# A DLRM tower: the last pair of looked-up tables summed in two halves, grams between them, and six diagonal reads a tile

## The chip, the cores and the metric

One NeuronCore of a Trainium2 chip runs the kernel. The metric is the device time of one execution in microseconds (us), and the median of several runs is what counts.

## The reference

For a batch of 512 items there are 26 tables, of 1,000 to 125,000 rows of 128 numbers, and one dense vector of 128 for each item. The 26 looked-up rows and the dense vector make 27 vectors. All pairs of them are multiplied (a dot product for each of 351 pairs), and these numbers and the dense vector, which comes in twice, go through three layers:

```python
e = jnp.stack([tbl_0[ids[:, 0]], ..., tbl_25[ids[:, 25]]], axis=1)
all_vecs = jnp.concatenate([dense_proj[:, None, :], e], axis=1)            # 512 x 27 x 128
interactions = jnp.einsum('bnd,bmd->bnm', all_vecs, all_vecs)
rows, cols = np.triu_indices(27, k=1)
z = jnp.concatenate([dense_proj, interactions[:, rows, cols]], axis=1)
h = jnp.concatenate([z, dense_proj], axis=1)                               # 512 x 607
h = jnp.maximum(h @ W_top1 + b_top1, 0.0)                                  # 607 x 512
h = jnp.maximum(h @ W_top2 + b_top2, 0.0)                                  # 512 x 256
y = h @ W_top3                                                             # 256 x 1
```

All of it is float32.

## The kernel before

The batch is cut into 4 tiles of 128 items. Everything before the layers serves to fill XT, which holds for each item its 27 vectors with the 128 features on the partitions. A vector's place in XT is its slot.

Twelve small tables (`PAIRS`, six pairs) don't go through a gather. Each is padded to 1,024 rows and loaded whole (`raw`, 128 partitions x 8 chunks x 128). ACT rounds it to a high part (`high_part`), DVE subtracts to get the low part (`low_part`), and DVE compares the ids, spread over all partitions, with the row numbers: this makes one-hot matrices, 8 chunks a pair, one instruction for a chunk of both tables (`hot_half`, L352). `pair` (L486) multiplies: for each chunk four matmuls, high and low part of two tables, each with 512 columns, one for each item of the batch. They sum in two banks of PSUM, which change with the pair (`PAIR_BANKS`). ACT empties both banks into XT (`empty_pair`), 512 columns a table. Here two chunk halves of a pair are `("pair", i, 0)` and `("pair", i, 1)`.

For the first pair the ids come by a shorter way: a row of 512 ids is loaded to one partition, cast to the type of matmuls (L367 on DVE, L431 on ACT), and spread over 128 partitions by a matmul with ones (L580), and both results are cast back (L369, L433). Ahead of and behind these two matmuls stand 12 and 8 transposes of the identity as a warm-up (`WARM`, L576, L583).

The other 14 tables are gathered by GpSimd, one indirect DMA for 128 rows of one table, 14 a tile and 56 in all (L292). They and the dense vector fill `vecs`, of which there are two, by turns of tiles. `rows` (L502) transposes them in groups of up to four slots on TensorE. A tile has four groups with 4, 4, 4 and 3 slots; the first holds the dense vector and 3 gathered ones. ACT or DVE copies a group into XT (L306), and the dense vector into dT as well (L305). A group (t, b), such as 3_1, is group b of tile t. `("rows", t, b)` waits until its gathers have landed.

`gram` (L523) makes the products: for two items at a time a matmul of their 54 columns of XT (27 slots each) by 52 (slots 1 to 26), so that 64 matmuls (128 instructions, as one of float32 is two) serve a tile, in four parts of 16. ACT and DVE copy each part to GT (L316). SyncE writes GT of a tile to DRAM in 4 DMAs (`save`, L232) and reads it back as Z (L266), laid out for layer one: of every row n of the 28 saved the columns m > n in nine blocks (`BLOCKS`), each of up to 3 columns and of a height that covers the triangle. Z has 3 x 128 rows; `w1_rows` puts the rows of W_top1 in the same order on the host, with a row of zeros for what isn't wanted.

Layers one, two and three (`one` L544, `two` L560, `three` L570) run tile by tile, with `relu` by ACT and DVE. The dense rows of W_top1 are added once (L401), as the dense vector comes in twice. 

The order is written by hand. `program()` is one list of steps; each engine walks it and does what is its own, so the order on TensorE, DVE and ACT follows from it. SyncE has an order of its own: loads, then `save(0)`, `save(1)`, the blocks of tile 0 and 1, then `save(2)` and so on. GpSimd's is the order of tiles and groups. `ROW_ENGINE` gives the copies of groups to ACT as long as DVE has one-hots to make, and then by turns to both. The step list ends, before the change:

```python
steps += gram[0] + gram[1] + rows[2][2:] + gram[2] + rows[3][:2]
steps += one[0] + rows[3][2:3] + two[0] + one[1] + three[0] + rows[3][3:] + gram[3]
steps += two[1] + one[2] + three[1] + two[2] + three[2] + one[3] + two[3] + three[3]
```

Of the kernel before, what the change touches and what calls it, by code (L numbers as in the profile page):

```python
# [4 lines left out]
P = 128  # L5
BATCH, D = 512, 128
# [17 lines left out]
WARM = (12, 8)  # L24
# [23 lines left out]
PAIR_BANKS = [(0, 1), (2, 3)]  # L48
ROW_BANKS = [4, 5]
# [13 lines left out]
HEIGHTS = [26, 24, 20, 18, 14, 11, 8, 5, 2]  # L63
BLOCKS = []
for _n, _rows in enumerate(HEIGHTS):
    _top = NCOL - KT * _n
    _low = max(_top - KT + 1, 1)
    BLOCKS.append((_low - 1, _top - _low + 1, _rows, sum(HEIGHTS[:_n])))


def program():
    rows = {t: [("rows", t, b) for b in range(len(turns(t)))] for t in range(TILES)}
    after_pair = {0: rows[0][:1], 1: rows[0][1:3], 2: rows[0][3:] + rows[1][:1], 3: rows[1][1:2], 4: rows[1][2:],
                  5: rows[2][:2]}
    steps = [("start",)]
    for i in range(NP):
        steps += [("pair", i, 0)]
        if i + 1 < NP:
            steps += [("high", i + 1), ("low", i + 1), ("hot", i + 1, 0)]
        steps += [("pair", i, 1)]  # L80
        if i + 1 < NP:
            steps += [("hot", i + 1, 1)]
        steps += after_pair[i][:1] + [("pairout", i)] + after_pair[i][1:]
    steps += [("add",)]
# [4 lines left out]
    steps += gram[0] + gram[1] + rows[2][2:] + gram[2] + rows[3][:2]  # L89
    steps += one[0] + rows[3][2:3] + two[0] + one[1] + three[0] + rows[3][3:] + gram[3]  # L90
    steps += two[1] + one[2] + three[1] + two[2] + three[2] + one[3] + two[3] + three[3]
# [5 lines left out]
OH_END = PROGRAM.index(("pair", NP - 1, 1))  # L97
# [15 lines left out]
def evacuated(q):  # L113

    return ("dve", "act")[q % 2], q // 2 + 1

# [6 lines left out]
def dlrm_tower(nc, dense, ids, hot_ids, hot_tables, tables, w1, b1, w2, b2, w3, scratch, out):  # L123
    ctx = ExitStack()
    with ctx:  # L125
# [11 lines left out]
        GT = sb("GT", [P, 2, TWO * NCOL, GROUPS])  # L137
# [7 lines left out]
        ids_r = sb("ids_r", [64, BATCH], F32R)  # L145
        ones = sb("ones", [64, P], F32R)
# [4 lines left out]
        hot = sb("hot", [P, CH, 2, BATCH], F32R)  # L151
        w1_sb = sb("w1_sb", [P, KT, H1])
# [12 lines left out]
        ones_set = sem("ones_set")  # L165
        ids_round = [sem(f"ids_round{s}") for s in range(2)]
# [19 lines left out]
        pair_out = sem("pair_out")  # L186
        turned = sem("turned")
# [22 lines left out]
        def _(sp):  # L210
# [15 lines left out]
            def save(t):  # L226
# [31 lines left out]
            sp.wait_ge(pads_set, 1)  # L258
            save(0)
            save(1)  # L260
            for t in range(TILES):
                if t >= 2:
                    save(t)
                sp.wait_ge(saved[t], 16 * QUAD)
                for col, cols, height, at in BLOCKS:
                    sp.dma_start(  # L266
                        Z[at:at + height, t, :, 0:cols, :].rearrange("p j k g -> p j (k g)"),
                        scratch[t].rearrange("j n c -> n j c")[0:height, :, col * GROUPS:(col + cols) * GROUPS],
                    ).then_inc(z_in[t], 16)
# [38 lines left out]

        def empty_gram(eng, name, copy, t, k):
# [26 lines left out]
        def _(dve):  # L336
# [54 lines left out]
            for step in PROGRAM:  # L391
# [12 lines left out]
                if kind == "rows":  # L404
                    empty_rows(dve, "dve", copy, *at)
# [235 lines left out]
```

## Time and profile before

| | us |
|---|---|
| median of 3 runs | 110.48 (109.75 to 110.64) |
| the profiled execution | 108.75 |
| its span, first to last instruction | 107.0 |
| TensorE busy in it | 96.2 |
| VectorE (DVE) busy | 64.3 |
| ScalarE (ACT) busy | 41.7 |
| GpSimd (POOL) busy | 59.5 |

The profile is of one execution. All starts below are us from the start of its span. PE stands for TensorE's matmuls, PEld for its weight loads, SPq for SyncE's queue of DMA issues. A busy time of matmuls holds the drain of the last one, so a stream of n matmuls is best measured from the first start to the next stream's start.

### The profile page before, as it was taken

What the parts mean: (1) busy time and instruction counts of PE and PEld (TensorE: products, weight loads), DVE (VectorE), ACT (ScalarE), POOL (GpSimd) and SP (SyncE); (2) the same over time, 40 slices, a digit from 0 to 9 for tenths busy, and PEclk for the clock granted to TensorE, in tenths of its full rate; (3) what the DMA queues carried; (4) which work ended last, traced back from release to release, by engine and by line L of the source; (5) the groups of instructions that cost most, each with busy time, mean ns of one, the idle gap of its engine ahead of it and who ended that gap; (6) DMA issues with size and microseconds to landing.
All of it is one profiled execution on the core that took longest, in us unless ns stands there. A gap on an engine that the chain in (4) does not pass through costs nothing.

```text
span 107.0 us, 2411 instructions
## 1 busy us (share of the span) xinstructions
PE 96.2 (90%) x994; PEld 84.7 (79%) x994; DVE 64.3 (60%) x104; ACT 41.7 (39%) x59; POOL 59.5 (56%) x63
## 2 busy tenths in 40 slices
PE   3999999999999999999994998955999799987972
PEld 3787887888888888888883997945999699976961
DVE  5299999999999899999605244250152242123131
ACT  1590707906926926917408324212202211200200
POOL 2777777787777777787777777777730000000000
PEclk9999999999999999999999999999999999999998
DMA  2999999879779579982111135655632003220000
GB/s 49 240 376 391 388 305 221 348 182 313 251 192 342 205 173 353 380 255 55 49 49 49 49 90 175 187 139 120 165 104 49 5 6 90 67 56 3 0 6 0
DMA packets 9192, 17.32 MB, mean 162 GB/s; under 512 B 4374, under 2 KB 5018, under 8 KB 9180
## 3 DMA queue, kind: packets, MB, share of 16 engines
q1 hardware_dynamic: 7098, 12.95, 39.0%
q0 software_dynamic: 1792, 3.67, 12.3%
q10 hardware_dynamic: 290, 0.53, 1.4%
q8 instruction: 8, 0.13, 0.5%
q14 instruction: 4, 0.03, 0.1%
HBM read 15.65 MB, written 1.49 MB: 160 GB/s over the span
## 4 chain that ended last, share of the span: by engine, by line
PE 69%; DVE 12%; POOL 8%; issue 5%; DMA 4%; POOLq 1%
PE bank_ps L486 34%; PE bank_ps L544 13%; PE bank_ps L560 7%; POOL vecs L292 7%; DVE hot L363 5%; PE bank_ps L502 5%; DMA vecs<-tbl,idx 4%; PE bank_ps L523 3%; PE bank_ps L576 3%; DVE low L378 2%; DVE low L359 2%; PE bank_ps L570 2%; POOLq L125 1%; DVE h2T L384 1%; PE bank_ps L580 1%
## 5 line engine op out<-in xcount | busy, mean ns | idle before, releaser
L292 POOL DMA_INDIRECT vecs<-tbl,idx x56 | 58.7, 1049 | 18.1 <-issue 16.5
L486 PE MATMUL bank_ps<-hot,high 128*128 128x512 f32 x96 | 31.1, 408 | 0.2 <-DVE hot L352 0.2
L486 PE MATMUL bank_ps<-hot,low 128*128 128x512 f32 x96 | 30.4, 401 | 0.0
L419 ACT ACTIVATE XT<-bank_ps 128x512 f32<-128x512 f32 (+1 forms) x24 | 20.3, 969 | 20.9 <-PE bank_ps L502 16.5
L352 DVE TENSOR_SCALAR hot<-hot_id,row 128x1024 fp32r<-128x1024 int32 x40 | 27.2, 748 | 0.0
L486 PEld LDWEIGHTS bank_ps<-hot,low 128*128 128x128 f32 x96 | 18.6, 194 | 4.1
L486 PEld LDWEIGHTS bank_ps<-hot,high 128*128 128x128 f32 x96 | 18.3, 196 | 4.2 <-DVE hot L352 0.5
L523 PE MATMUL bank_ps<-XT 128*54 128x52 f32 x512 | 13.4, 213 | 2.9 <-ACT XT L419 2.2
L523 PEld LDWEIGHTS bank_ps<-XT 128*54 128x54 f32 x512 | 13.1, 130 | 3.5 <-issue 1.8
L419 ACT ACTIVATE high<-raw 128x1024 fp32r<-128x1024 f32 (+1 forms) x14 | 12.5, 944 | 3.3 <-DMA raw<-hot_tables 3.3
L544 PE MATMUL bank_ps<-Z,w_sb 128*128 128x128 f32 x96 | 13.4, 276 | 0.0
L544 PEld LDWEIGHTS bank_ps<-Z,w_sb 128*128 128x128 f32 x96 | 12.0, 192 | 0.1
L359 DVE TENSOR_TENSOR low<-raw,high 128x1024 fp32r<-128x1024 f32 x10 | 11.7, 1213 | 0.5 <-ACT high L419 0.5
L384 DVE TENSOR_SCALAR h1T<-bank_ps,b_sb 128x128 f32<-128x128 f32 x8 | 2.8, 351 | 13.4 <-PE bank_ps L544 13.4
L316 DVE COPY GT<-bank_ps 128x416 f32<-128x416 f32 x8 | 4.7, 592 | 9.7 <-PE bank_ps L523 9.7
L502 PE MATMUL bank_ps<-ident,vecs 128*128 128x128 f32 x60 | 8.5, 275 | 2.2 <-DMA vecs<-tbl,idx 2.2
L447 ACT ACTIVATE h1T<-bank_ps,b_sb 128x128 f32<-128x128 f32 x8 | 2.9, 367 | 17.8 <-PE bank_ps L544 17.8
L502 PEld LDWEIGHTS bank_ps<-ident,vecs 128*128 128x128 f32 x60 | 6.9, 140 | 3.4 <-issue 2.4
L419 ACT ACTIVATE GT<-bank_ps 128x416 f32<-128x416 f32 x8 | 4.1, 517 | 11.2 <-PE bank_ps L523 11.2
L560 PE MATMUL bank_ps<-h1T,w_sb 128*128 128x128 f32 x64 | 8.0, 278 | 0.5 <-issue 0.5
L560 PEld LDWEIGHTS bank_ps<-h1T,w_sb 128*128 128x128 f32 x64 | 7.5, 192 | 0.7 <-issue 0.7
L384 DVE TENSOR_SCALAR h2T<-bank_ps,b_sb 128x128 f32<-128x128 f32 x8 | 2.4, 346 | 6.9 <-PE bank_ps L560 6.9
(33 smaller groups left out, 46.5 us busy)
## 6 DMA issues: line engine op xcount, KB each, us to landing
raw<-hot_tables SPq DMA_DIRECT2D x10, 512.0 KB, 7.1
hot_id<-hot_ids SPq DMA_DIRECT2D x5, 512.0 KB, 5.1
scratch<-GT SPq DMA_DIRECT2D x16, 91.0 KB
vecs<-tbl,idx POOLq DMA_INDIRECT x56, 4.6
w_sb<-w SPq DMA_DIRECT2D x1, 768.0 KB, 7.4
raw<-hot_tables ACTq DMA_DIRECT2D x2, 256.0 KB, 3.8
raw<-hot_tables SPq DMA_DIRECT2D x2, 256.0 KB, 4.6
w1d_sb<-w SPq DMA_DIRECT2D x1, 512.0 KB, 9.9
```

Source lines behind the costliest of these rows:

```text
L292: pool.indirect_dma_start(vecs[:, t % 2, slot - BASE, :], None, tables[f], bass.IndirectOffsetOnAxis(ap=idx[:, t, f:f + 1], axis=0),).then ...
L316: copy(GT[:, t % 2, :, GK * k:GK * (k + 1)], gram_bank(q)).then_inc(pulled[name], 1)
L352: dve.tensor_scalar(hot[:, c, :, first * P:], hot_id[:, i % 2, :, first * P:], row[:, c:c + 1], None, ALU.is_equal).then_inc(hot_set, 1)
L359: dve.tensor_tensor(low[:, i % 2, s], raw[:, n % RAWS], high[:, i % 2, s].bitcast(F32), ALU.subtract).then_inc(low_set, 1)
L363: dve.tensor_scalar(hot[:, c], hot_id[:, 0], row[:, c:c + 1], None, ALU.is_equal).then_inc(hot_set, 1)
L384: return dve.tensor_scalar(o, i, bias, 0.0, ALU.add, ALU.max)
L419: return nc.scalar.activation(o, i, ACT.Copy)
L486: mm = nc.tensor.matmul(bank[PAIR_BANKS[i % 2][s]][:, first:, :].rearrange("p t b -> p (t b)"), part[:, i % 2, s, c, :], hot[:, c, s, firs ...
L502: mm = nc.tensor.transpose(bank[ROW_BANKS[n % 2]][:, i, :], vecs[:, t % 2, slot - BASE, :], ident[:])
L523: mm = nc.tensor.matmul(gram_bank(q)[64 * i:64 * i + TWO * NVEC, :, g], XT[:, t, b:b + TWO, :].rearrange("p b s -> p (b s)"), XT[:, t, b:b ...
L544: mm = nc.tensor.matmul(bank[H1_BANKS[u % 2]][:, 0, :], weights[:, u * P:(u + 1) * P], moving, start=i == 0, stop=i == len(tiles) - 1)
L560: mm = nc.tensor.matmul(bank[H2_BANK][:, c, :], w2_sb[:, u, c * P:(c + 1) * P], h1T[:, at % 2, u, :], start=u == 0, stop=u == UC - 1)
```

## The change

Six things are changed.

- The last pair (pair 5) isn't summed by `pair` but by `last(h, chunks)`: half h is tiles 2h and 2h+1, with 256 columns a matmul, and has banks of its own (`LAST_BANKS`). Half 0 is summed whole. Of half 1 four chunks are summed ahead of the grams of tiles 0 and 1, and four behind them. ACT and DVE empty one table each (`empty_last`).
- Grams wait for their own half of the last pair alone (`last_out`), and all their matmuls have 54 columns for 52, as slot 0 is taken in.
- The order behind pair 4 is new.
- The ids of the first pair are cast into a cleared 128-partition row of `hot` (a new DVE memset of 128x1024), and the spreading matmuls have 128 rows. DVE's memsets of two banks and of Z go behind its cast of the ids.
- The warm-up is 8 and 8 matmuls of ones by ones, where it was 12 and 8 transposes of the identity. It waits for `ones_set` alone.
- Z is read along the diagonals of the matrix of products: a step of one row down is 28 columns (`STEP`) on, so that one DMA reads the same distance s = m - n (modulo 27) for all rows. Six DMAs a tile, where there were nine. SyncE's order is save 0, save 1, fetch 0, fetch 1, save 2, fetch 2, save 3, fetch 3, as before.

```diff
-WARM = (12, 8)
+WARM = (8, 8)
+LAST_BANKS = [PAIR_BANKS[(NP - 1) % 2], PAIR_BANKS[NP % 2]]
...
-HEIGHTS = [26, 24, 20, 18, 14, 11, 8, 5, 2]
...
+STEP = NVEC + 1
+Block = namedtuple("Block", "row rows s cols at kt")
+BLOCKS = [Block(0, NCOL, 1 + KT * b, KT, NCOL * b, 0) for b in range(4)]
+BLOCKS += [Block(0, P - 4 * NCOL, 13, 2, 4 * NCOL, 0), Block(P - 4 * NCOL, 5 * NCOL - P, 13, 1, 4 * NCOL, 2)]
...
-    steps += gram[0] + gram[1] + rows[2][2:] + gram[2] + rows[3][:2]
...
+    steps += [("last", 0, range(CH))] + rows[2][:1] + [("lastout", 0)] + rows[2][1:2] + [("last", 1, range(HALF))]
+    steps += gram[0] + gram[1] + [("last", 1, range(HALF, CH))] + rows[2][2:] + [("lastout", 1), ("add",)] + rows[3][:1]
+    steps += gram[2] + one[0] + rows[3][1:2] + two[0] + one[1] + rows[3][2:] + three[0]
+    steps += gram[3] + two[1] + one[2] + three[1] + two[2] + three[2] + one[3] + two[3] + three[3]
...
+        def empty_last(eng, name, copy, h):
+            s = ("act", "dve").index(name)
+            eng.wait_ge(last_summed, h + 1)
+            tiles = slice(2 * h, 2 * (h + 1))
+            copy(XT[:, tiles, :, SLOT_OF[PAIRS[-1][0][s]]], bank[LAST_BANKS[h][s]][:, tiles, :]).then_inc(last_out[h], 1)
...
-            for n in GRAM_BANKS[1:]:
-                dve.memset(bank[n][:], 0.0).then_inc(gram_cleared, 1)
-            dve.memset(Z[96:128, :, :, KT - 1, :], 0.0).then_inc(pads_set, 1)
+            dve.memset(ids_r.bitcast(F32), 0.0).then_inc(ids_cleared, 1)
...
-                copy(ids_r[0:1, :], ids_i[0:1, :]).then_inc(ids_round[0], 1)
+                dve.wait_ge(ids_cleared, 1)
+                copy(ids_r[0:1, 0, :], ids_i[0:1, :]).then_inc(ids_round[0], 1)
+                for n in GRAM_BANKS[1:]:
+                    dve.memset(bank[n][:], 0.0).then_inc(gram_cleared, 1)
+                dve.memset(Z[96:128, :, :, KT - 1, :], 0.0).then_inc(pads_set, 1)
...
+            def last(h, chunks):
+                i = NP - 1
+                tiles = slice(2 * h, 2 * (h + 1))
+                if chunks[0] == 0:
+                    pe.wait_ge(pair_out, 2 * (i - 1 + h))
+                for c in chunks:
+                    if h == 0:
+                        pe.wait_ge(hot_set, CH * i + c + 1)
+                    for part in (high, low):
+                        for s in range(2):
...
+                            mm = nc.tensor.matmul(
+                                bank[LAST_BANKS[h][s]][:, tiles, :].rearrange("p t b -> p (t b)"),
+                                part[:, i % 2, s, c, :], hot[:, c, s, 2 * h * P:2 * (h + 1) * P],
...
-                    pe.wait_ge(pair_out, 2 * sum(first <= t for _, first in PAIRS))
+                    pe.wait_ge(pair_out, 2 * (NP - 1))
+                    pe.wait_ge(last_out[half_of(t)], 2)
...
-                                              XT[:, t, b:b + TWO, 1:NVEC], start=True, stop=True)
+                                              XT[:, t, b:b + TWO, :], start=True, stop=True)
...
-            pe.wait_ge(ident_set, 2)
+            pe.wait_ge(ones_set, 1)
             for _ in range(WARM[0]):
-                nc.tensor.transpose(bank[PAIR_BANKS[0][0]][:, 0, :], ident[:], ident[:])
-            pe.wait_ge(ones_set, 1)
+                nc.tensor.matmul(bank[PAIR_BANKS[0][0]][:, 0, :], ones[:], ones[:], start=True, stop=True)
```

What the new list does to the engines is shown by their instructions in order. This is TensorE before, behind pair 4's transposes: the last two rows of matmuls of pair 5, then the groups (`ident,vecs`), grams (`XT`) and layer one (`dT`, `Z`). A row is a line, an operation, what is written from what, its size, and how many follow each other.

```order
L486 MATMUL bank_ps<-hot,high 128x512 x2
L486 MATMUL bank_ps<-hot,low 128x512 x2
L502 MATMUL bank_ps<-ident,vecs 128x128 x8
L523 MATMUL bank_ps<-XT 54x52 x128
L502 MATMUL bank_ps<-ident,vecs 128x128 x7
L523 MATMUL bank_ps<-XT 54x52 x64
L502 MATMUL bank_ps<-ident,vecs 128x128 x8
L544 MATMUL bank_ps<-dT,w1d_sb 128x128
```

TensorE now, at the grams of tiles 0 and 1. Both sides of them have matmuls of `last`, whose columns are 256; this shows the end of the first four chunks of half 1 and the start of its other four.

```order
L531 MATMUL bank_ps<-hot,high 128x256 x2
L531 MATMUL bank_ps<-hot,low 128x256 x2
L568 MATMUL bank_ps<-XT 54x54 [waits taken_act,gram_cleared,last_out0,pair_out]
L568 MATMUL bank_ps<-XT 54x54 x47
L568 MATMUL bank_ps<-XT 54x54 [waits pulled_dve]
```

The grams have moved between the two parts of half 1, and they wait for `last_out0`, the copies of half 0, and of `pair_out` for pair 4 only.

TensorE now, a little further on: the end of half 1, the groups 2_2, 2_3 and 3_0 in a row, and gram 2, with the semaphores that each waits for.

```order
L531 MATMUL bank_ps<-hot,low 128x256 x2
L547 MATMUL bank_ps<-ident,vecs 128x128 [waits gathered2_2,taken_act]
L547 MATMUL bank_ps<-ident,vecs 128x128 x3
L547 MATMUL bank_ps<-ident,vecs 128x128 [waits gathered2_3,taken_act]
L547 MATMUL bank_ps<-ident,vecs 128x128 x2
L547 MATMUL bank_ps<-ident,vecs 128x128 [waits gathered3_0,dense_in3,taken_dve]
L547 MATMUL bank_ps<-ident,vecs 128x128 x3
L568 MATMUL bank_ps<-XT 54x54 [waits taken_dve,taken_act,pulled_act,last_out1,pair_out]
```

Group 3_0 has moved from behind gram 2 to ahead of it, and 3_1 from ahead of layer one of tile 0 to behind it.

DVE before, from its second instruction to the first one-hots.

```order
L340 CAST row<-row_i 128x8 [waits row_set]
L342 MEMSET bank_ps 128x512 x2
L343 MEMSET Z 32x16x32
L367 CAST ids_r<-ids_y 1x512 [waits first_ids_in0,row_set]
L369 CAST hot_id<-bank_ps 128x512 [waits ids_spread]
L363 TENSOR_SCALAR hot<-hot_id,row 128x1024 [waits hot_id_set]
```

DVE now, the same stretch.

```order
L359 CAST row<-row_i 128x8 [waits row_set]
L360 MEMSET hot 128x1024
L385 CAST hot<-ids_y 1x512 [waits ids_cleared,first_ids_in0,row_set]
L387 MEMSET bank_ps 128x512 x2
L388 MEMSET Z 32x16x32
L390 CAST hot_id<-bank_ps 128x512 [waits ids_spread]
L380 TENSOR_SCALAR hot<-hot_id,row 128x1024 [waits hot_id_set]
```

The three memsets went behind the cast of the ids, and one of 128x1024 came in ahead of it.

## Rows read from the trace of the kernel before

**Rows 1.** The page, part 4: shares of the chain of work that ended last.
```profile
PE 69%; DVE 12%; POOL 8%; issue 5%; DMA 4%; POOLq 1%
```

**Rows 2.** Timeline 0 to 17: start, us, engine, line, out<-in, count, [idle before].
```profile
1.28 1.02 DVE L342 MEMSET bank_ps<- 128x512 f32 x2
...
2.98 0.41 DVE L367 CAST ids_r<-ids_y 1x512 fp32r<-1x512 int32 x1
...
3.46 0.63 ACT L419 ACTIVATE ids_r<-ids_y 1x512 fp32r<-1x512 int32 x1
...
4.38 0.79 PE L580 MATMUL bank_ps<-ids_r,ones 1*128 1x512 f32 x2
...
6.77 2.08 PE L486 MATMUL bank_ps<-hot,high 128*128 128x512 f32 x4
...
10.35 0.81 PE L486 MATMUL bank_ps<-hot,high 128*128 128x512 f32 x2
...
16.84 0.73 PE L486 MATMUL bank_ps<-hot,high 128*128 128x512 f32 x2 [0.24 <-DVE hot L352]
```

**Rows 3.** Timeline 47 to 66, the last pair and the first grams.
```profile
47.27 5.39 DVE L352 TENSOR_SCALAR hot<-hot_id,row 128x1024 fp32r<-128x1024 int32 x8
...
48.91 0.70 PE L486 MATMUL bank_ps<-hot,high 128*128 128x512 f32 x2
...
56.30 1.04 PE L502 MATMUL bank_ps<-ident,vecs 128*128 128x128 f32 x8
56.50 2.71 ACT L419 ACTIVATE XT<-bank_ps 128x512 f32<-128x512 f32 x3 [4.37 <-PE bank_ps L486]
...
58.85 6.61 PE L523 MATMUL bank_ps<-XT 128*54 128x52 f32 x256 [1.51 <-ACT XT L419]
```

**Rows 4.** Busy time by stretch (stretch, us, busy of each engine, PEclk, DMA, GB/s).
```profile
7.00:17.00 10.00, 9.76 (x38) 7.73 (x38) 10.00 (x15) 3.51 (x6) 7.97 (x7) 1.00 1.02 338
...
64.00:74.00 10.00, 7.08 (x204) 6.49 (x198) 3.36 (x6) 2.56 (x6) 7.56 (x9) 1.00 0.59 159
```

**Rows 5.** Timeline 65 to 75, around gram 2 and layer one.
```profile
66.09 1.59 SPq L232 DMA_DIRECT2D scratch<-GT  x4
67.06 3.41 PE L523 MATMUL bank_ps<-XT 128*54 128x52 f32 x128 [0.69 <-ACT XT L419]
67.73 6.98 SPq L266 DMA_DIRECT2D Z<-scratch  x18
73.30 0.63 PE L502 MATMUL bank_ps<-ident,vecs 128*128 128x128 f32 x4 [2.24 <-DMA vecs<-tbl,idx]
73.96 0.67 ACT L419 ACTIVATE XT<-bank_ps 128x512 f32<-128x512 f32 x1 [2.64 <-PE bank_ps L502]
```

**Rows 6.** The chain that ended last, from 68.75 to 88.3: start, us, what.
```profile
68.75 4.41 DMA vecs<-tbl,idx
...
73.92 3.71 PE bank_ps L544 x32
77.63 0.44 PE bank_ps L502 x4
78.07 1.79 PE bank_ps L560 x16
79.85 3.57 PE bank_ps L544 x32
...
84.20 0.69 issue
84.89 3.41 PE bank_ps L523 x128
```

**Rows 7.** Gathers: issues on POOL, and median landing of seven issued from 48.46.
```profile
51.11 1.02 POOL L292 DMA_INDIRECT vecs<-tbl,idx  x1 [0.30 <-issue]
...
77.49 0.94 POOL L292 DMA_INDIRECT vecs<-tbl,idx  x1 [0.30 <-issue]
...
vecs<-tbl,idx POOLq DMA_INDIRECT x7, 2.6
```

More of the change, by code:

```diff
@@ L2 @@
 from concourse import mybir
+from collections import namedtuple
 from contextlib import ExitStack
@@ L96 @@
 ROWS = [s for s in PROGRAM if s[0] == "rows"]
-OH_END = PROGRAM.index(("pair", NP - 1, 1))
+OH_END = PROGRAM.index(("last", 1, range(HALF, CH)))
 TILE_ORDER = [s[1] for s in PROGRAM if s[0] == "two"]
@@ L115, in evacuated, with half_of @@
     return ("dve", "act")[q % 2], q // 2 + 1
+def half_of(t):
+    return t * 2 // TILES
 def relu_done(t, u):
@@ L151, in dlrm_tower @@
         hot = sb("hot", [P, CH, 2, BATCH], F32R)
+        ids_r = hot[:, CH - 1]
         w1_sb = sb("w1_sb", [P, KT, H1])
@@ L186, in dlrm_tower @@
         pair_out = sem("pair_out")
+        last_summed = sem("last_summed")
+        last_out = [sem(f"last_out{h}") for h in range(2)]
         turned = sem("turned")
@@ L403, in _ @@
                     dve.wait_ge(w3_in, 32)
+                if kind == "lastout":
+                    empty_last(dve, "dve", copy, *at)
                 if kind == "rows":
@@ L462, in _ @@
                     act.wait_ge(w3_in, 32)
+                if kind == "lastout":
+                    empty_last(act, "act", copy, *at)
                 if kind == "rows":
@@ L572, in three @@
                 mm.then_inc(y_summed, 1)
-            pe.wait_ge(ident_set, 2)
+            pe.wait_ge(ones_set, 1)
             for _ in range(WARM[0]):
-                nc.tensor.transpose(bank[PAIR_BANKS[0][0]][:, 0, :], ident[:], ident[:])
-            pe.wait_ge(ones_set, 1)
+                nc.tensor.matmul(bank[PAIR_BANKS[0][0]][:, 0, :], ones[:], ones[:], start=True, stop=True)
             for s in range(2):
                 pe.wait_ge(ids_round[s], 1)
-                nc.tensor.matmul(bank[SPREAD_BANKS[s]][:].rearrange("p t b -> p (t b)"), ones[32 * s:32 * s + 1, :],
-                                 ids_r[32 * s:32 * s + 1, :], start=True, stop=True).then_inc(ids_spread, 1)
+                nc.tensor.matmul(bank[SPREAD_BANKS[s]][:].rearrange("p t b -> p (t b)"), ones[:], ids_r[:, s, :],
+                                 start=True, stop=True).then_inc(ids_spread, 1)
+            pe.wait_ge(ident_set, 2)
             for _ in range(WARM[1]):
-                nc.tensor.transpose(bank[PAIR_BANKS[0][0]][:, 0, :], ident[:], ident[:])
-            work = {"pair": pair, "rows": rows, "gram": gram, "one": one, "two": two, "three": three}
+                nc.tensor.matmul(bank[PAIR_BANKS[0][0]][:, 0, :], ones[:], ones[:], start=True, stop=True)
+            work = {"pair": pair, "last": last, "rows": rows, "gram": gram, "one": one, "two": two, "three": three}
             for step in PROGRAM:
@@ L600, in w1_rows @@
     rows = np.full((P, KT + 2), zero)
-    for col, cols, height, at in BLOCKS:
-        for kt in range(cols):
-            m = col + kt + 1
-            for n in range(min(m, height)):
-                rows[at + n, kt] = pair(n, m)
+    for block in BLOCKS:
+        for n in range(block.row, block.row + block.rows):
+            for kt in range(block.cols):
+                m = n + block.s + kt
+                if m < NVEC:
+                    rows[block.at + n - block.row, block.kt + kt] = pair(n, m)
+                elif 2 * (block.s + kt) < STEP:
+                    rows[block.at + n - block.row, block.kt + kt] = pair(n + 1, m - NVEC)
     rows[:, KT] = np.arange(D)
```

69 lines of the change are left out of this document (34 added, 35 removed).

## The prediction

> **What bounds the kernel now.** I read the chain of waits first [rows 1]: 69% of the span is TensorE, 12% VectorE, 8% GpSimd and 4% DMA of the gathers. So TensorE sets the time nearly throughout, and what can be won is its late start and the places where it stands still. The timeline shows these.
>
> The start: DVE casts the first ids at 2.98, the two spread matmuls run from 4.38 to 5.17, and what DVE and ACT cast of them feeds the one-hots. Pair 1's first matmul starts at 16.84 after 0.24 us of waiting for DVE's one-hot [rows 2]. PE had finished pair 0 by then, although its first eight matmuls took from 6.77 to 10.35, 0.45 us each, against 0.23 later (32 from 48.91 to 56.30). 512 columns are 0.43 us at 1.2 GHz and 0.21 at 2.4, so those eight ran at the lower level, while the granted clock is printed as 1.00 for that stretch [rows 2, 3, 4]. The start is bound by DVE and not by a slow PE.
>
> From pair 1 to pair 5 PE has no gap. The last pair starts at 48.91. DVE makes its eight one-hots from 47.27 to 52.66, 0.67 us each, and PE needs 0.91 us for a chunk. Then come 8 transposes and a wait of 1.51 us until ACT has emptied the pair's banks (ACT's stretch from 56.50 to 59.21), and the grams of tiles 0 and 1 from 58.85 [rows 3]. Then follow 0.69 us of waiting ahead of gram 2, 2.24 us for the gather of tile 3's second group [rows 5], and 0.69 us ahead of gram 3 (84.20 to 84.89). From gram 3's end at 88.30 it is 18.7 us to the span's end at 107.0, in a chain of layers whose order the change leaves alone [rows 6].
>
> **The change, part by part.** I walk TensorE through the new order with durations of the old rows.
>
> *Start.* PE no longer waits for the identity, its warm-up is 8 matmuls for 12 transposes, and DVE's memsets of two banks and of Z stand behind the cast of the ids. A memset of 128x1024 is new ahead of it: two of 512 columns took 1.02 us, so it costs about 1.0 and takes the place of those. DVE's cast may come 0 to 0.5 us earlier, but the second spread matmul needs ACT's cast, which ended at 4.09 (3.46 + 0.63) and doesn't move [rows 2]. The spread can then end 0.2 to 0.3 us earlier. I take 0.3 us, with 0.6 and -0.2 as ends (the latter if DVE's moved memsets, 1.5 us from 3.4 at the latest, end behind the spread). A warm-up that lifts the clock shortens pair 0 on PE by up to 8 x 0.22 = 1.8 us. I cost that at nothing, as DVE's one-hots and low parts cover it and set the start of pair 1.
>
> *The last pair's sum for tiles 0 and 1.* 32 matmuls of 256 columns. No row has this width with this type. The nearest is layer one: a weight load of 128 columns and a pass over 128 for each instruction, 3.57 us for 32, 0.112 each [rows 6]. Bounds: 0.107, half the time of 512 columns at 2.4 GHz, and 0.23, the price of 512, if the width didn't matter. I take 0.114, so 3.65 us, and both halves together 7.3 us, as now. But PE now eats a chunk in 0.46 us and DVE makes one in 0.67. PE starts at 48.6, the last one-hot comes at 52.35 (52.66 - 0.3), and the sum ends at 52.8: a new wait of 0.6 us.
>
> *The wait ahead of the grams.* The transposes of tile 2's first group (0.44 for 4 [rows 6]) end at 53.25. The second group needs gather 34, counted from 0, issued at 51.11. Gathers of this stretch took 2.6 us to land [rows 7], so it comes at 53.7, and the group ends at 54.15. Four chunks of the sum for tiles 2 and 3, 16 x 0.114, run to 56.0. Behind them hide ACT's copies: dT and XT of the first group (0.3 + 0.67 [rows 5]) and 256 columns of the pair, half of the 1.0 it has for 512 (2.71 less 0.67, by two [rows 3]), ready at 54.8. Gram 0 starts at 56.0, 2.85 us earlier than now; grams 0 and 1 take 6.6 us to 62.6; the other four chunks end at 64.4.
>
> *Grams of 54 columns for 52.* 256 instructions took 6.61 us, 25.8 ns each [rows 3]. In proportion to the columns it is 0.25 us more for two tiles and 0.5 for four; the other end is 0. I take half. The Trainium skill, "TensorEngine Tiling (Array Packing)", section "Instruction Overhead", says that a matmul of one column costs as much as one of 60. By that rule the term is 0 and the total 0.25 us better. The row has one width only and can't tell the two apart.
>
> *Three transposed groups in a row, then gram 2.* The groups 2_2 and 2_3 (tile 2, its third and fourth, as the order names them) end at 65.2. Group 3_0 waits for gather 44, which was issued eleven gathers ahead of the last, 77.49 - 11 x 1.25 = 63.75 [rows 7]. The ends for its landing are 2.6 and 4.4 us, the latter the landing of gather 48 among the saves and fetches [rows 6]. Those come some 3 us earlier now and meet it. I take 2.9: landed at 66.65, the group done at 67.1, gram 2 from 67.2. So the 2.85 us of lead are eaten again, and gram 2 starts where it does now, 67.06 [rows 5]. The gain is what comes behind it: layer one of tile 0 (3.71) now runs from 73.9, and in the new order from 70.6 to 74.3, with no group and no wait of 2.24 us between. Z of tile 0 must be there at 70.6. Save 1 stood at 66.09 and the fetches were issued from 67.73, 18 in 6.98 us [rows 5]. Save 1 can start at 63.3 now and six fetches are issued in 2.3 us, so Z is on its way by 67.5 and lands before 70. If it didn't, layer one would be late by as much.
>
> *Six DMAs a tile for nine.* Z lands 1.2 us sooner. No wait for it stands in the old trace, so this pays only by making the order above possible.
>
> *To gram 3.* Group 3_1 (gather 48 had landed at 73.16) ends at 74.75, layer two of tile 0 takes 1.8 to 76.55, layer one of tile 1 3.6 to 80.15, the groups 3_2 and 3_3 0.44 and three quarters of that, to 80.9; the last gather, 55, is issued at 77.49 and lands at 80.1 [rows 6, 7]. Layer three runs while ACT copies the last three vectors (0.6, from 0.67 for four [rows 5]), so gram 3 starts at 81.5, and 81.7 with the wider grams. Now it is 84.89: 3.2 us earlier. Its own width costs 0.06, which leaves 3.1.
>
> Sum: 3.1 us off the span of 107.0, so 103.9, and off the profiled execution's 108.75, so 105.65. The median of the runs shown, 110.48, lies 1.7 us above that execution. I take the difference off the median: **107.4 us**. GpSimd's queue of gathers bounds the gain, as no edit touches it: gram 3 can't start before gather 55 has landed, been transposed and been copied, 80.1 + 0.33 + 0.6 = 81.0. More than 3.9 us isn't to be had.
>
> **Rivals.**
> - *The gathers are later.* With 4.4 us for gather 44, group 3_0 ends at 68.6 and all behind it is 1.5 us later: a gain of 1.6, 108.9. For it: saves and fetches run at that time, and gather 48 was slow among them. Against it: the 2.6 us of the stretch before.
> - *All the way to the floor*: a faster start, grams that cost nothing more, gathers at 2.6: 3.9 us, 106.6.
> - *Weight loads come out from behind 256 columns.* At 0.16 us instead of 0.114 (between the bounds of 0.107 and 0.23) 64 of them cost 2.9 us more, and nearly nothing is won: 110.3. Against it: layer one hides a load of 128 columns behind as much time.
> - *The clock falls, and the kernel is slower.* Ahead of gram 2 PE has nothing but 11 transposes and a wait, from 64.4 to 67.2, 2.8 us. In the old trace such a stretch, from gram 2's end at 70.5 to 73.9, 3.4 us, passed at a granted clock of 1.00 [rows 4, 5]. The fall decides if the new stretch gets clearly longer, and with gather 44 at 4.4 us it is 4.3. Then gram 2 and layer one (3.4 + 3.7 us) take twice as long: 7.1 us against the 1.6 that are left of the gain, 5.5 slower, 116.0. The Trainium skill, "TensorE: Matmul & The Clock Gate", section "Part 4: PE-mode transpose", says that transposes don't bring the full clock. The 20 transposes of the old warm-up agree: eight matmuls behind them ran at the lower level.
>
> **How the numbers follow.** Chances: forecast 0.56, late gathers 0.17, floor 0.08, exposed loads 0.12, clock 0.07. A measurement of this kernel can tell about 1%, 1.1 us, from no change. Faster by more than that are the first three, 0.81; within it the exposed loads, 0.12; slower the clock, 0.07. The range is 105.9 (the floor, less the scatter of a median of runs that lie 0.9 apart) to 109.7, between late gathers and exposed loads; it leaves out the clock and most of the exposed loads.
>
> **What would show it.** Right: gram 0 near 56.0 without waiting for ACT; a new PE wait of some 0.6 us for one-hots ahead of 52.8; a PE wait for vecs ahead of gram 2 at about 67; no such wait ahead of layer one; gram 3 near 81.7; a tail of 18.7 us. Wrong: 256-column matmuls at over 0.13 us each; a granted clock below 1.00 between 64 and 75; layer one waiting for Z; pair 1 starting at 16.8 or later.

## The result, and the profile after

The changed kernel takes 105.78 us in the median of 4 runs (105.74 to 105.92), the kernel before 110.12 beside it (108.50 to 110.64). The ratio is 0.9695, with a 95% interval of 0.9599 to 0.9791; it counts only executions within 1.5% of the fastest of their kernel, and the two medians themselves stand at 0.9606. The profiled execution takes 105.74, its span is 103.9; before they were 108.75 and 107.0.

The timeline of the changed kernel's start, the rows that answer to [rows 2]:

```profile
1.05 1.97 PE L621 MATMUL bank_ps<-ones 128*128 128x128 f32 x8 [1.05 <-DVE ones L357]
...
1.33 0.91 DVE L360 MEMSET hot<- 128x1024 f32 x1 [0.15 <-issue]
...
2.32 1.28 ACT L442 ACT_TABLE_LOAD   x1 [2.32 <-DVE hot L360]
2.38 0.41 DVE L385 CAST hot<-ids_y 1x512 fp32r<-1x512 int32 x1
...
3.62 0.63 ACT L442 ACTIVATE hot<-ids_y 1x512 fp32r<-1x512 int32 x1
...
4.29 0.80 PE L624 MATMUL bank_ps<-hot,ones 128*128 128x512 f32 x1 [0.66 <-ACT hot L442]
...
6.66 2.08 PE L512 MATMUL bank_ps<-hot,high 128*128 128x512 f32 x4
...
10.24 1.05 PE L512 MATMUL bank_ps<-hot,high 128*128 128x512 f32 x2
...
16.73 0.73 PE L512 MATMUL bank_ps<-hot,high 128*128 128x512 f32 x2
```

DVE's cast came 0.6 us earlier, but ACT's came 0.16 later: its table load now stands behind DVE's memset of `hot`, for which ACT waits. Pair 1 starts at 16.73, 0.11 us earlier than at 16.84. The first eight matmuls take from 6.66 to 10.24, 0.45 us each, as before: the new warm-up didn't lift the clock any sooner.

The timeline from the last pair to gram 3, for [rows 3] and [rows 5]:

```profile
47.16 5.39 DVE L369 TENSOR_SCALAR hot<-hot_id,row 128x1024 fp32r<-128x1024 int32 x8
...
48.80 0.48 PE L531 MATMUL bank_ps<-hot,high 128*128 128x256 f32 x2
...
51.28 0.51 PE L531 MATMUL bank_ps<-hot,high 128*128 128x256 f32 x2
...
53.19 1.12 PE L547 MATMUL bank_ps<-ident,vecs 128*128 128x128 f32 x8
...
56.14 6.61 PE L568 MATMUL bank_ps<-XT 128*54 128x54 f32 x256
...
62.68 0.50 PE L531 MATMUL bank_ps<-hot,high 128*128 128x256 f32 x2
...
64.69 0.93 PE L547 MATMUL bank_ps<-ident,vecs 128*128 128x128 f32 x7
65.09 5.99 SPq L269 DMA_DIRECT2D Z<-scratch  x12
...
66.76 0.63 PE L547 MATMUL bank_ps<-ident,vecs 128*128 128x128 f32 x4 [1.14 <-DMA vecs<-tbl,idx]
67.32 3.41 PE L568 MATMUL bank_ps<-XT 128*54 128x54 f32 x128
...
81.86 3.41 PE L568 MATMUL bank_ps<-XT 128*54 128x54 f32 x128 [0.35 <-ACT XT L442]
```

The 1.51 us of waiting ahead of the grams are gone and gram 0 starts 2.7 us earlier. Gram 2 starts where it did (67.06 before): its group waits for gather 44. Behind it no wait is left ahead of layer one. Gram 3 starts at 81.86 and not at 84.89, 3.03 us earlier, and from there to the end it is 22.0 us, where it was 22.1.

The chain that ended last, from the gather on (start, us, what). Before, it held the gather 48 that PE waited for [rows 6]. Now it goes back through GpSimd's queue of gathers to the first:

```profile
63.65 2.98 DMA vecs<-tbl,idx
66.63 0.14 issue
66.76 0.63 PE bank_ps L547 x4
67.39 3.34 PE bank_ps L568 x128
70.73 3.77 PE bank_ps L589 x32
74.50 0.44 PE bank_ps L547 x4
...
80.30 0.78 PE bank_ps L547 x7
```

And its shares on the page (part 4), beside [rows 1]: GpSimd has come from 8% to 46%.

```profile
POOL 46%; PE 31%; issue 14%; DMA 5%; DVE 1%; ACT 1%; POOLq 0%
```

### The profile page after: what moved, and what is told of

Its sections match the earlier page's. It is cut to its first block, busy times and chain, and to the rows that moved or that the text cites. A ratio compares the mean times of both kernels' runs of the same rounds, so it can differ in the third digit from the quotient of the medians.

```text
span 103.9 us, 2459 instructions
## 1 busy us (share of the span) xinstructions
PE 96.9 (93%) x1022; PEld 86.8 (83%) x1022; DVE 65.6 (63%) x105; ACT 41.8 (40%) x61; POOL 59.5 (57%) x63
## 4 chain that ended last, share of the span: by engine, by line
POOL 46%; PE 31%; issue 14%; DMA 5%; DVE 1%; ACT 1%; POOLq 0%
POOL vecs L305 46%; PE bank_ps L589 14%; PE bank_ps L605 7%; PE bank_ps L568 6%; DMA vecs<-tbl,idx 3%; PE bank_ps L615 2%; PE bank_ps L547 2%; DMA idx<-ids 2%; DVE h2T L405 1%; ACT XT L442 1%; DVE ids_y L409 0%; POOLq L125 0%
## 5 line engine op out<-in xcount | busy, mean ns | idle before, releaser
L442 ACT ACTIVATE XT<-bank_ps 128x512 f32<-128x512 f32 (+2 forms) x25 | 19.9, 919 | 16.3 <-PE bank_ps L547 16.3
L512 PE MATMUL bank_ps<-hot,high 128*128 128x512 f32 x80 | 26.3, 415 | 0.0
L512 PE MATMUL bank_ps<-hot,low 128*128 128x512 f32 x80 | 25.6, 405 | 0.0
L512 PEld LDWEIGHTS bank_ps<-hot,low 128*128 128x128 f32 x80 | 15.9, 199 | 3.5
L512 PEld LDWEIGHTS bank_ps<-hot,high 128*128 128x128 f32 x80 | 15.4, 198 | 3.3 <-DVE hot L380 0.3
L568 PE MATMUL bank_ps<-XT 128*54 128x54 f32 x512 | 13.4, 214 | 0.4 <-ACT XT L442 0.4
L335 DVE COPY GT<-bank_ps 128x432 f32<-128x432 f32 x8 | 4.9, 608 | 9.2 <-PE bank_ps L568 9.2
L442 ACT ACTIVATE GT<-bank_ps 128x432 f32<-128x432 f32 x8 | 4.2, 530 | 12.3 <-PE bank_ps L568 9.4
```

Source lines behind the costliest of these rows:

```text
L335: copy(GT[:, t % 2, :, GK * k:GK * (k + 1)], gram_bank(q)).then_inc(pulled[name], 1)
L442: return nc.scalar.activation(o, i, ACT.Copy)
L512: mm = nc.tensor.matmul(bank[PAIR_BANKS[i % 2][s]][:, first:, :].rearrange("p t b -> p (t b)"), part[:, i % 2, s, c, :], hot[:, c, s, firs ...
L568: mm = nc.tensor.matmul(gram_bank(q)[64 * i:64 * i + TWO * NVEC, :, g], XT[:, t, b:b + TWO, :].rearrange("p b s -> p (b s)"), XT[:, t, b:b ...
```

## The experiments

Four kernels undo or move one part of the changed kernel. Their spans are compared with that of its own profile, 103.9, and with those of its four executions, 103.9 to 104.1: it wasn't run again beside them. The kernel before was, and where its mean clock was 0.99 or more its spans were 106.1 to 107.4.

**The start of the kernel before.** Old warm-up, old spread with one row of ones, memsets ahead of the cast:

```diff
-WARM = (8, 8)
+WARM = (12, 8)
...
-                nc.tensor.matmul(bank[PAIR_BANKS[0][0]][:, 0, :], ones[:], ones[:], start=True, stop=True)
+                nc.tensor.transpose(bank[PAIR_BANKS[0][0]][:, 0, :], ident[:], ident[:])
...
-                nc.tensor.matmul(bank[SPREAD_BANKS[s]][:].rearrange("p t b -> p (t b)"), ones[:], ids_r[:, s, :],
+                nc.tensor.matmul(bank[SPREAD_BANKS[s]][:].rearrange("p t b -> p (t b)"), ones[32 * s:32 * s + 1, :],
```

> The changed kernel with the start of the one before: 12 and 8 transposes of the identity as warm-up, a spread by one row of ones, and DVE's memsets ahead of its cast. Theory (the start is worth 0.1 us and the gathers' queue swallows even that, as gram 2 waits for gather 44 at 66.6 whatever PE did): pair 1 starts at 16.8, gram 2 still at 67.3, the span within 0.1 us of 103.9. Rival (the real warm-up and the earlier spread carry part of the gain): the span is 0.5 us or more longer.

Measured: span 104.0, median 106.0. Pair 1 starts at 16.85, gram 2 at 67.41. The start is worth 0.1 to 0.2 us, which is no more than executions scatter by. Gram 2 starts 0.09 us later here, as GpSimd's first gather does (2.97, 2.85 in the changed kernel). That isn't shown to come from the start: in the traces of this study with the new start the first gather begins anywhere from 2.77 to 2.96.

**Nine reads in place of six.**

```diff
-BLOCKS = [Block(0, NCOL, 1 + KT * b, KT, NCOL * b, 0) for b in range(4)]
+HEIGHTS = [26, 24, 20, 18, 14, 11, 8, 5, 2]
```

> The changed kernel with the nine triangular reads a tile in place of the six diagonal ones; all else stays. Theory: three more issues of 0.4 to 0.5 us put Z of tile 0 at about 71, where layer one of tile 0 wants it at 71.0: layer one waits 0 to 0.6 us, the span is 103.9 to 104.5. Rival (the reads themselves bound nothing): 103.9. Rival (shorter queue is a main part of the gain): 105 or more.

Measured: span 103.9, median 105.78, the same as with six. Layer one of tile 0 starts at 70.73 and takes 3.77 us as there, so Z isn't late: the last of the nine reads is issued at 68.28, and the first matmul that needs Z runs at 70.99 without a wait. The diagonal reads by themselves bring nothing here.

**Gram 2 ahead of tile 3's first group.**

```diff
-    steps += gram[0] + gram[1] + [("last", 1, range(HALF, CH))] + rows[2][2:] + [("lastout", 1), ("add",)] + rows[3][:1]
-    steps += gram[2] + one[0] + ...
+    steps += gram[0] + gram[1] + [("last", 1, range(HALF, CH))] + rows[2][2:] + [("lastout", 1), ("add",)]
+    steps += gram[2] + rows[3][:1] + one[0] + ...
```

> The changed kernel with tile 3's first group behind gram 2 instead of ahead of it. Theory: gram 2 no longer waits for gather 44 but for ACT's copies only and starts at 66.6 instead of 67.3; the group hides behind it without a wait; layer one of tile 0 starts at 70.4 after the group and may wait for Z till 71; all behind is 0.3 to 0.7 us earlier: span 103.2 to 103.6. Rival (another stop follows at once, Z or gather 48 or 55): 103.9.

Measured: span 104.0, median 105.88: no gain. The timeline of this kernel shows the next stop, ACT's two copies, of group 2_3 and of its 256 columns of the last pair:

```profile
65.77 1.10 ACT L442 ACTIVATE XT<-bank_ps 128x384 f32<-128x384 f32 x2 [2.30 <-PE bank_ps L547]
...
66.97 3.41 PE L568 MATMUL bank_ps<-XT 128*54 128x54 f32 x128 [1.24 <-ACT XT L442]
...
70.31 0.66 PE L547 MATMUL bank_ps<-ident,vecs 128*128 128x128 f32 x4
```

Gram 2 starts 0.35 us earlier, and the group's 0.59 us then stand behind it. So the gather and ACT's copies bind within half a microsecond of each other. The rival had the span right, but the next stop is none of those that it named (Z, gather 48 or 55): it is ACT's copies. The theory had gram 2 start behind them at 66.6; it started at 66.97.

**The wait for one-hots filled.**

```diff
-    steps += [("last", 0, range(CH))] + rows[2][:1] + [("lastout", 0)] + ...
+    steps += [("last", 0, range(CH - 1))] + rows[2][:1] + [("last", 0, range(CH - 1, CH)), ("lastout", 0)] + ...
```

> The changed kernel with the transposes of tile 2's first group ahead of the last chunk of the first half-width sum, where PE waits for DVE's one-hots. Theory: the 0.4 us of transposes fit into the wait, gram 0 starts 0.4 us earlier (55.7), and the end doesn't move, since gram 2 still waits for gather 44: span 103.9 within 0.1. Rival (PE's own work sets the end all along): 103.5.

Measured: span 103.9, median 105.96. Gram 0 started at 56.29, no earlier: group 2_1 now waits 0.22 us for its own gather, until 53.83. The end was as the theory had it, but since the 0.4 us didn't arrive at gram 0 at all, this run doesn't tell it from the rival. Two of these stops (one-hots and a gather) lie on top of each other too.

**Which part carries the gain?** Three kernels have some of the parts alone. The first is the kernel before with the order behind the grams only:

```diff
-    steps += gram[0] + gram[1] + rows[2][2:] + gram[2] + rows[3][:2]
-    steps += one[0] + rows[3][2:3] + two[0] + one[1] + three[0] + rows[3][3:] + gram[3]
+    steps += gram[0] + gram[1] + rows[2][2:] + rows[3][:1]
+    steps += gram[2] + one[0] + rows[3][1:2] + two[0] + one[1] + rows[3][2:] + three[0]
+    steps += gram[3] + ...
```

> The kernel before with the new order of the steps behind the grams of tiles 0 and 1 alone (groups 2_2, 2_3 and 3_0 in a row, gram 2, layer one of tile 0, 3_1, ...); the last pair, the start, the nine reads stay. Theory (the wait for ACT ahead of the grams makes no difference in itself, since gather 44 paces gram 2; but save 1 is late here): gram 2 starts at 67.2 as before, layer one of tile 0 waits for Z until about 72.5, the span is 107.0 less 1.2, some 105.8. Rival (the order is the whole gain): 104.0. Rival (the split sum is the main part): 106.7 or more. If the clock's falls in the kernel before come from the stretch ahead of layer one with transposes and waiting only (3.4 us, here 2 at most), all executions stay at a mean granted clock of 0.99 or more.

The second adds the six reads and the 54 columns to that:

```diff
+BLOCKS = [Block(0, NCOL, 1 + KT * b, KT, NCOL * b, 0) for b in range(4)]
...
-        ids_r = sb("ids_r", [64, BATCH], F32R)
...
+        ids_r = hot[0:64, CH - 1, 0]
...
-                                              XT[:, t, b:b + TWO, 1:NVEC], start=True, stop=True)
+                                              XT[:, t, b:b + TWO, :], start=True, stop=True)
```

With 54 columns the copies of the grams take more of SBUF, and with a tile of its own for the first ids the kernel ran out of it, by 192 bytes a partition at the tile of h2T. So the ids lie in `hot` here, as they do in the changed kernel.

> The kernel before with the new order and the six diagonal reads (and so grams of 54 columns), without the split sum and without the new start. Theory: in the kernel with the new order alone layer one of tile 0 waits 1.9 us for Z, as save 1 comes at 66.1 and nine reads are issued after it; three reads less make Z of tile 0 land 1.1 us sooner, so the wait is 0.8 us and the span 106.7 less 1.1, 105.6. The rest of the way to 103.9 is the earlier save, which the split sum alone gives. Rival (the reads pay nothing here either, as the transfers and not their issue set when Z lands): 106.5 or more.

The third is the changed kernel with the old order from gram 2 on:

```diff
-    steps += gram[0] + gram[1] + [("last", 1, range(HALF, CH))] + rows[2][2:] + [("lastout", 1), ("add",)] + rows[3][:1]
-    steps += gram[2] + one[0] + rows[3][1:2] + two[0] + one[1] + rows[3][2:] + three[0]
+    steps += gram[0] + gram[1] + [("last", 1, range(HALF, CH))] + rows[2][2:] + [("lastout", 1), ("add",)]
+    steps += gram[2] + rows[3][:2] + one[0] + rows[3][2:3] + two[0] + one[1] + three[0] + rows[3][3:]
```

> The changed kernel with the old order from gram 2 on (gram 2, 3_0, 3_1, layer one of tile 0, 3_2, ...); split sum, start and six reads stay. Theory: gram 2 starts at 66.5, layer one of tile 0 waits for gather 48 until 72 to 73 and is 1.3 to 2.5 us later than in the changed kernel: span 105.2 to 106.4. Rival (the split sum is the main part): 104.4 or less.

| kernel | profiled span | less than 107.0 | spans of its executions with a mean clock of 0.99 or more | what layer one of tile 0 waited for |
|---|---|---|---|---|
| order alone | 106.7 | 0.3 | 105.9 and 106.7 | Z, 1.91 us |
| order and six reads | 105.9 | 1.1 | 105.9 to 108.2 (5) | Z, 1.32 us |
| split sum, start and six reads | 106.4 | 0.6 | 105.8 to 106.4 (11) | gather 48, 1.81 us |
| all | 103.9 | 3.1 | 103.9 to 104.1 (4) | nothing |

The kernel before has 106.1 to 107.4 in its 24 such executions. So of the first three only the third is set apart from it, by 0.7 us between the medians beside each other (106.1 and 106.8), and the first two aren't told from it or from each other by their times. What parts them is read from their traces. The last row is clear of all.

The chain of the kernel with the order alone:

```profile
66.06 0.31 SPq L232
...
70.50 0.37 SPq L266
...
70.91 2.87 DMA Z<-scratch
...
73.82 3.62 PE bank_ps L544 x30
```

Save 1 starts at 66.06, the last read of tile 0 is issued at 70.91 and lands 2.87 us later, and only then does layer one go on (30 of its 32 matmuls; the first two need no Z). With six reads the save is as late, the last read is issued at 69.96 and layer one goes on at 72.98:

```profile
66.08 0.31 SPq L231
...
69.96 2.98 DMA Z<-scratch
...
72.98 3.62 PE bank_ps L552 x30
```

The parts don't add: 0.3 and 0.6 apart in the profiles, 3.1 together. The order needs Z of tile 0 by 71, and that needs the grams of tiles 0 and 1 some 2.7 us earlier, which the split gives; the split alone leads into the wait for gather 48. Without the new start the changed kernel has 104.0, and without the six reads 103.9, so order and split carry the gain (the start and the reads left out together weren't tried). I had put order alone at 105.8, with layer one going on at about 72.5. It went on at 73.82, as the last read landed only 2.87 us after its issue. And gram 2 started at 68.08, not 67.2, as gather 44 landed later, at 67.4. For order and six reads I had 105.6 and a wait of 0.8 us; it was 105.9 and 1.32.

**One gather more.** Is gather 44 really what paces gram 2?

```diff
+                            if (t, b) == (2, 3) and slot == slots[-1]:
+                                pool.indirect_dma_start(
+                                    spare[:], None, tables[f],
+                                    bass.IndirectOffsetOnAxis(ap=idx[:, t, f:f + 1], axis=0),
+                                ).then_inc(spare_in, 16)
```

> The changed kernel with one gather more on GpSimd's queue, into a tile that nobody reads, behind gather 41 and so ahead of 42 to 55. Theory (gather 44 paces gram 2, and gram 2 paces the rest): gather 44 is issued 1.25 us later, at 64.9, and lands at 67.9; gram 2 starts at 68.6, 1.25 us later, less nothing: span 105.1 to 105.2. Rival (PE's own work or ACT's copies pace gram 2 and the gather only happens to land near): 104.3 or less.

Measured: span 106.9 in the profile, 3.0 us longer, and not 1.25. Gram 2 starts at 68.71, 1.39 later, as the theory had it. But then it takes 4.93 us and not 3.34. Timeline of this kernel, and its busy time by stretch (the number ahead of the DMA share is the granted clock):

```profile
64.73 0.93 PE L554 MATMUL bank_ps<-ident,vecs 128*128 128x128 f32 x7
68.15 0.63 PE L554 MATMUL bank_ps<-ident,vecs 128*128 128x128 f32 x4 [2.50 <-DMA vecs<-tbl,idx]
68.71 5.00 PE L575 MATMUL bank_ps<-XT 128*54 128x54 f32 x128
```

```profile
66.00:68.00 2.00, 0.00 (x0) 0.00 (x0) 1.15 (x3) 0.78 (x2) 1.54 (x2) 1.00 0.74 193
68.00:70.00 2.00, 1.85 (x48) 1.71 (x50) 1.03 (x3) 0.00 (x0) 1.39 (x3) 0.90 0.53 135
70.00:72.00 2.00, 2.00 (x48) 2.00 (x48) 0.47 (x1) 0.33 (x1) 1.70 (x2) 0.50 0.40 99
72.00:74.00 2.00, 2.00 (x51) 1.94 (x48) 0.61 (x1) 0.35 (x2) 1.39 (x3) 0.75 0.13 37
74.00:76.00 2.00, 2.00 (x21) 2.00 (x20) 0.27 (x1) 0.75 (x2) 1.54 (x2) 1.00 0.44 124
```

From 64.7 to 68.7 PE had only transposed and waited. Behind 68 the clock was granted at half (1.2 GHz), for a stretch that ends before 74; it cost gram 2 1.6 us. Three of this kernel's four executions have a mean clock of 0.983 or 0.984 and a span of 106.9 to 107.0. The fourth has 0.997 and 104.5. That is only 0.4 to 0.6 us above the changed kernel, less than the 1.25 of the theory and near its rival's 104.3; it has no trace, so why it is so short stays open.

**Matmuls in that wait.** The same kernel with work for nobody in it:

```diff
-    steps += gram[0] + gram[1] + [("last", 1, range(HALF, CH))] + rows[2][2:] + [("lastout", 1), ("add",)] + rows[3][:1]
+    steps += gram[0] + gram[1] + [("last", 1, range(HALF, CH))] + rows[2][2:] + [("lastout", 1), ("add",), ("fill",)] + rows[3][:1]
...
+            def fill():
+                for n in range(9):
+                    nc.tensor.matmul(bank[H2_BANK][:].rearrange("p t b -> p (t b)"), high[:, 0, 0, 0, :],
+                                     hot[:, n % CH, 0, :], start=True, stop=True)
```

> The kernel with one gather more, and nine matmuls of 512 columns, whose result nobody reads, ahead of group 3_0, in the wait of 2.5 us for gather 44 (now 45th of the queue). Theory (without them the clock fell to half for 3.2 us of gram 2, after 4.0 us in which PE only transposed and waited, and that cost 1.6 of the 3.0 us by which that kernel's span was longer): the matmuls keep the clock at 2.4 GHz, gram 2 takes 3.34 us again, the span is 105.3 (103.9 + 1.4) and every execution has a mean clock of 0.99 or more. Rival (the clock fell for another reason): mean clocks of 0.984 and 106.9 in most executions, as without them (3 of 4).

Measured: span 105.5, gram 2 takes 3.34 us, all six executions have mean clocks of 0.998 or more and spans of 105.2 to 105.6. Its chain:

```profile
64.92 3.29 DMA vecs<-tbl,idx
...
68.34 0.63 PE bank_ps L554 x4
68.97 3.34 PE bank_ps L575 x128
```

So in both traces gather 44 paces gram 2, which starts 1.39 and 1.58 us later. Six executions are 1.1 to 1.7 us longer than the changed kernel's four, for 1.25 us more of queue, and what went beyond that was the clock. The one execution of 104.5 doesn't fit this. The kernel before had low clocks beside both of these kernels (5 of 7 and 9 of 17).

**The same in the kernel before.** Nine such matmuls between groups 3_0 and 3_1, in the wait of 2.24 us ahead of layer one:

```diff
-    steps += gram[0] + gram[1] + rows[2][2:] + gram[2] + rows[3][:2]
+    steps += gram[0] + gram[1] + rows[2][2:] + gram[2] + rows[3][:1] + [("fill",)] + rows[3][1:2]
```

> The kernel before with nine matmuls of 512 columns, whose result nobody reads, between groups 3_0 and 3_1, where PE waits 2.24 us for gather 48: 2.05 us of work in that wait. Theory (in a part of the executions of the kernel before the clock falls after the 3.4 us from gram 2's end to layer one, in which PE only transposes and waits): the profiled span stays 107.0 within 0.3, and all executions have a mean granted clock of 0.99 or more, so their median comes to the level of the profiled execution, 108 to 109. Rival (the clock falls for another reason or elsewhere): the executions of this kernel show mean clocks of 0.97 to 0.985 as often as those of the kernel before beside them (5 of 8 in the last comparison).

Measured: span 106.9 in the profile, median 108.94 beside 109.64, and a mean clock below 0.99 in 1 of 12 executions; the kernel before had it in 12 of 23 beside it (if the two didn't differ, chance would part them so far in about one case of 75). The median span of those 12 is 108.85, of the other 11 106.8: a low clock goes with 2.0 us. Over all comparisons of this study it had it in 31 of 55, with spans of 107.6 to 110.3 where the others have 106.1 to 107.4. The changed kernel and its first four variants had it in none of 20.

Not all of it is settled. The kernel with the order alone had low clocks in 4 of 6 and the one with order and six reads in 5 of 10, though their stretches between gram 2 and the rest of layer one are shorter than the 3.4 us of the kernel before (2.4 and 1.8, two of layer one's matmuls among them), while the kernel with the old tail order has 2.9 us there and a low clock in 1 of 12. What the first two share with the kernel before, and the last hasn't, are the 2.5 us of transposes and waiting ahead of gram 0. A stretch of 2.6 us ahead of gram 2 (64.69 to 67.32), as the changed kernel has it without those, came with no fall. Whether it is the stretch ahead of gram 0 and a second one behind it that bring the fall wasn't tried, and no trace of the kernel before holds a fall, so where its clock falls isn't seen. What is shown is that filling the second stretch makes the fall rare (1 of 12 against 12 of 23).

**A next step.** Groups 2_2 and 2_3 ahead of the second part of half 1, 3_0 behind gram 2, and layer one of tile 3 ahead of layer three of tile 2:

```diff
-    steps += gram[0] + gram[1] + [("last", 1, range(HALF, CH))] + rows[2][2:] + [("lastout", 1), ("add",)] + rows[3][:1]
-    steps += gram[2] + one[0] + ...
-    steps += ... two[2] + three[2] + one[3] + two[3] + three[3]
+    steps += gram[0] + gram[1] + rows[2][2:] + [("last", 1, range(HALF, CH)), ("lastout", 1), ("add",)]
+    steps += gram[2] + rows[3][:1] + one[0] + ...
+    steps += ... two[2] + one[3] + three[2] + two[3] + three[3]
...
-OH_END = PROGRAM.index(("last", 1, range(HALF, CH)))
+OH_END = PROGRAM.index(("gram", 0, 0))
```

`OH_END` marks the step from which on the copies of groups go by turns to ACT and DVE; it moves so that 2_2 and 2_3 are still shared out.

> A next step on the changed kernel: groups 2_2 and 2_3 ahead of the second part of half 1, so that ACT's copies lie under matmuls; 3_0 behind gram 2; layer one of tile 3 ahead of layer three of tile 2, whose wait for DVE it fills. Theory: gram 2 starts at 66.5 rather than 67.3, gather 44 and ACT's copies are both out of the way, which gives 0.4 us, and the swap in the tail 0.2: span 103.3. Rival (Z of tile 0, or the last gather, is the next stop at once): 103.7 or more.

Measured: span 103.2, median 105.28 of 6 runs (105.03 to 105.65); the kernel before beside it 109.64, ratio 0.9708 (0.9663 to 0.9754). Gram 2 starts at 66.51 and gram 3 at 81.43, 0.43 earlier than in the changed kernel. In the tail the wait ahead of layer three of tile 2 is gone and one of 0.51 ahead of layer two of tile 3 has come:

```profile
66.51 3.41 PE L568 MATMUL bank_ps<-XT 128*54 128x54 f32 x128 [0.81 <-issue]
...
81.43 3.41 PE L568 MATMUL bank_ps<-XT 128*54 128x54 f32 x128 [0.35 <-ACT XT L442]
...
97.91 2.02 PE L605 MATMUL bank_ps<-h1T,w_sb 128*128 128x128 f32 x16 [0.51 <-issue]
```

Its runs and those of the changed kernel weren't made side by side, so 0.5 us is a difference of medians from two comparisons; the profiled spans say 0.7, and the six spans are 103.2 to 103.9 for 103.9 to 104.1. The forecast of 103.3 for the profile was 0.1 too high.

## Why the prediction came out as it did

*The walk through the new order* held. It put the span at 103.9, and it is 103.9. Its stations: gram 0 at 56.0, measured 56.14; gather 44 landed at 66.65, measured 66.63; gram 2 at 67.2, measured 67.32; gram 3 at 81.7, measured 81.86; no wait left ahead of layer one. The single terms were less exact, and their errors cancelled or were swallowed by the gather:

- *Start*: 0.3 us taken, 0.11 measured. The step that ACT's cast "doesn't move" failed. It moved by 0.16, with its table load, behind DVE's new memset, and without that the start would have gained 0.27 by an estimate (0.11 + 0.16).
- *256 columns*: 0.114 us an instruction taken, 0.12 measured (two in 0.24), 0.4 us more for the 64. The weight loads stay covered.
- *Wait for one-hots*: 52.8 forecast as the sum's end, 53.19 measured. The last one-hot came at 52.55, and the four matmuls behind it and the way from DVE to PE took 0.64 and not 0.45. The new wait of 0.6 us is there, in pauses ahead of 51.28, 51.94 and 52.61: the 32 matmuls took 4.39 us, and at 0.12 each they would take 3.84.
- *Grams of 54 columns*: 0.12 us for two tiles taken. Grams 0 and 1 take from 56.14 to 62.68, 6.54 us, and before from 58.85 to 65.39, 6.54 us. Two columns more cost nothing. By the rule of "Instruction Overhead" in the Trainium skill's "TensorEngine Tiling (Array Packing)" the term was 0: the trace agrees.
- *Group 2_1's gather at 53.7*: about right. The group starts at 53.68 in the changed kernel, without a wait, and where PE came to it earlier it waited for the gather until 53.83. It and the one-hots bind within 0.2 us of each other.

*"Six DMAs a tile pay only by making the order possible"* was wrong for this kernel. With nine reads it is as fast. Where the save is late they shorten the wait for Z from 1.91 to 1.32 us in the traces, as the last read is issued at 69.96 and not at 70.91; whether that shows in the time (105.9 and 106.7 in the profiles) the scatter leaves open. The earlier save, from the split, is what makes the order possible.

*GpSimd's queue as the bound*: right in kind. It paces gram 2 by gather 44, but ACT's copies end only 0.35 us ahead of it, and the prediction's walk doesn't have them there. The floor by gather 55 wasn't reached, as layer one and two of tiles 0 and 1 fill all the time between.

*The time itself* came 1.6 us below the forecast of 107.4, and at 105.78 it is 0.1 us below the lower end of the range, 105.9. But the kernel before was also faster beside it than in the runs that the forecast started from: 110.12 and not 110.48. By the ratio of the medians, 0.9606, 110.48 becomes 106.1, inside the range; by the ratio of 0.9695 it becomes 107.1. The step that failed is "I take the difference off the median". It holds only if both medians lie equally far above their profiled executions. The changed kernel's lies right at its own (105.78 and 105.74), the old one's 1.4 above. For the cause the later comparisons speak: the kernel before has a low mean clock in 31 of 55 executions, worth some 2 us, and the changed kernel and its first four variants in none of 20. The clocks of the old kernel's own runs beside the result aren't on record.

*The rival of the falling clock* had the right mechanism, the right point and the wrong price. I gave it 7.1 us, for all of gram 2 and layer one at half speed. One gather more brought it about, after 4.0 us of transposes and waiting, and it cost 1.6 us of gram 2. It also had the wrong kernel: I took it that the old stretch of 3.4 us passes at full clock, from the one execution that I had, and in more than half of its executions the mean clock of the kernel before is lower (31 of 55). *Late gathers* and *exposed weight loads* didn't happen: 2.98 us for gather 44, 0.12 us for a matmul.

## What to carry to other kernels

Where each part of a change ends in a wait that another part takes away, a part measured alone says little: order and split gave 0.3 and 0.6 us apart, in front of a wait for Z and one for a gather, and 3.1 together. Walk the whole new order, with the landing times of the transfers as fixed stations, and see at each which is last. And look at the granted clock over many executions, not in one profile: a stretch in which TensorE only transposes and waits can cost part of what follows half its speed, and nine matmuls in the wait, whose result nobody reads, took that away.

## What the runs showed of the hardware

- The clock fell to half behind 4.0 us of transposes and waiting and made gram 2 take 4.93 us for 3.34, and the mean clock was as low in 3 of 4 executions. With nine matmuls of 512 columns in the wait the mean clock was 0.998 or more in 6 of 6.
- Eight matmuls of ones by ones, 128 columns wide, take 0.21 us each at the start ((1.97 - 0.48) / 7), like the transposes that they replaced, and didn't bring the full clock either: the next eight matmuls of 512 columns took 0.45 us each. The granted clock is printed as 1.00 there, so in this stretch it must be read from durations.
- An ACT wait that stands ahead of its first activation holds back its table load as well (2.16 before, 2.32 with the wait for DVE's memset, 2.17 with the old start put back).
- The last read of Z landed 2.87 and 2.98 us after its issue in the two kernels whose layer one waited for it, and within 2.7 us in the one with nine reads (68.28 to 70.99).
